# Weighing the expert rows on ScalarE and adding them on GpSimd, in a new order of all engines

**Profiler page.** The page is one execution under the profiler, slowest core; times in us unless marked ns, Lnnn a source line. Parts: engine busy times, 40 slices in busy tenths (PEclk is TensorE's granted clock), DMA queues, the critical chain, the costliest instruction groups (busy, mean ns, idle before and its releaser), DMA issues.

```text
span 1516.9 us, 19541 instructions
## 1 busy us (share of the span) xinstructions
PE 1118.7 (74%) x6049; PEld 867.6 (57%) x6049; DVE 1257.8 (83%) x1530; ACT 799.7 (53%) x1626; POOL 764.1 (50%) x596
## 2 busy tenths in 40 slices
PE   4476687968878797867969696784977878597734
PEld 2335475856657575655747475572755657475632
DVE  4634989898987998878988989696789998799975
ACT  3424466575646565464656656373545657365321
POOL 2073433365654455375455445647724545554683
PEclk9966798999989998888989899797989989899867
DMA  7333232342525252241423334152332516242111
GB/s 214 99 99 94 56 107 76 102 130 57 148 63 150 56 153 78 81 139 53 149 78 109 87 101 120 39 163 74 114 98 56 147 44 180 53 136 79 32 38 35
DMA packets 111559, 147.40 MB, mean 97 GB/s; under 512 B 15776, under 2 KB 85088, under 8 KB 110944
## 3 DMA queue, kind: packets, MB, share of 16 engines
q1 hardware_dynamic: 102240, 125.15, 27.6%
q0 software_dynamic: 8192, 16.79, 3.4%
q10 hardware_dynamic: 1024, 4.20, 2.1%
HBM read 113.95 MB, written 32.14 MB: 96 GB/s over the span
## 4 chain that ended last, share of the span: by engine, by line
PE 51%; POOL 13%; issue 12%; ACT 11%; DVE 10%; DMA 2%; SPq 1%; ACTq 0%; DVEq 0%; POOLq 0%
PE ps_t L739 8%; PE ps_r L788 8%; PE ps_h L660 7%; PE ps_f L668 6%; PE ps_q L739 6%; PE ps_t L746 4%; POOL prod L1276 3%; PE ps_k L726 3%; POOL rows_in L1302 3%; POOL got L1317 3%; POOL sqx L1267 2%; ACT hid L1124 2%; DVE pat L1697 1%; POOL prod L1284 1%; DVE xy L1489 1%
## 5 line engine op out<-in xcount | busy, mean ns | idle before, releaser
L1284 POOL TENSOR_TENSOR prod<-expo,vT 128x512 f32<-128x512 f32 x192 | 237.1, 1269 | 138.4 <-DVE u L1697 98.0
L788 PE MATMUL ps_r<-sqx,mats 128*128 128x512 f32 x256 | 163.8, 773 | 186.1 <-POOL sqx L1267 164.7
L1276 POOL TENSOR_TENSOR prod<-kq 128x1024 f32<-128x1024 f32 x64 | 150.0, 2366 | 291.7 <-ACT kq L1059 291.6
L1124 ACT ACTIVATE hid<-ps_h,w_tile 128x128 f32<-128x128 f32 x624 | 178.0, 370 | 145.7 <-PE ps_h L660 144.5
L660 PEld LDWEIGHTS ps_h<-turned,w_tile 128*128 128x128 f32 x1248 | 173.3, 208 | 79.1 <-issue 54.2
L1697 DVE TENSOR_REDUCE pat<-prod 128x128 f32<-128x2048 f32 x96 | 217.1, 2276 | 0.5
L660 PE MATMUL ps_h<-turned,w_tile 128*128 128x128 f32 x1248 | 182.4, 293 | 39.5 <-issue 19.9
L788 PEld LDWEIGHTS ps_r<-sqx,mats 128*128 128x128 f32 x256 | 54.2, 235 | 244.5 <-POOL sqx L1267 170.2
L1267 POOL TENSOR_TENSOR sqx<-sqx,sqy 128x512 f32<-128x512 f32 x64 | 87.3, 1384 | 204.6 <-ACT sqy L1039 143.7
L1673 DVE TENSOR_TENSOR prod<-expo,ps_v 128x2048 f32<-128x2048 f32 x80 | 180.7, 2280 | 7.8 <-PE ps_t L739 6.3
L1668 DVE TENSOR_TENSOR prod<-ps_q,kq 128x1024 f32<-128x1024 f32 x128 | 150.4, 1216 | 38.4 <-PE ps_q L844 21.4
(11 more groups left out here) (267 smaller groups left out, 2130.8 us busy)
## 6 DMA issues: line engine op xcount, KB each, us to landing
w_tile<-w_cat SPq DMA_DIRECT2D x156, 514.0 KB
x_tile<-rows_in SPq DMA_DIRECT2D x156, 64.0 KB, 2.8
rows_out<-turned SPq DMA_DIRECT2D x156, 64.0 KB
rows_in<-u SPq DMA_DIRECT2D x2, 2496.0 KB, 11.9
yacc<-in_L_attn_query_dram SPq DMA_DIRECT2D x16, 256.0 KB, 4.3
out_dram<-yacc SPq DMA_DIRECT2D x16, 256.0 KB, 3.1
x_sb<-in_L_attn_query_dram SPq DMA_DIRECT2D x11, 256.0 KB, 4.2
b_tile<-b_parts SPq DMA_DIRECT2D x156, 0.8 KB
```

The source lines that it names most:

```text
L788: nc.tensor.matmul(ps_r[:, bank, :], m, sqx[:, g, :], start=True, stop=True).then_inc(sig.sem, 1)
L1124: act.activation(hid[:, n % 2, c, :], ps_h[:, c, :], ACT.Gelu, bias=w_tile[:, n % WS, HID + HC * C + c:HID + HC * C + c + 1]).then_inc(hid ...
L1276: last = pool.tensor_tensor(set_of(2, part), q, other, ALU.mult)
L1284: last = pool.tensor_tensor(dst[:, at], w[:, at], v[:, at], ALU.mult)
```

**Timings so far.**

| | us |
|---|---|
| median of 3 runs (lowest, highest) | 1520.07 (1517.04, 1521.86) |
| the profiled execution, its time | 1518.64 |
| its span in the profile | 1516.9 |
| TensorE busy (matmul) | 1118.7, 74% |
| VectorE busy | 1257.8, 83% |
| ScalarE busy | 799.7, 53% |
| GpSimd busy | 764.1, 50% |

**Reference program.**

```python
xn = layernorm(x)                                      # x: 16 x 512 x 128
# attention per token: 8 heads x 16 channels
q, k, v = split(xn @ W_qkv.T + b_qkv)
qq, kq, vq = (z / norm(z) * exp(1j * phases) for z in (q, k, v))
q_ent, k_ent = entangle(qq), entangle(kq)              # depth 3, head i controls head i+1
coh = exp(1j * angle(sum(vq, heads)))
for c in range(4):
    pattern = einsum("bsid,bsjd->bsij", conj(qa), ka)  # qa, ka: q_ent, k_ent scaled by circuit c
    scores = abs(pattern * exp(1j * w[c])) ** 2 / 4
    amps = sqrt(softmax(scores) + 1e-12)
    co = einsum("bsij,bsjd->bsid", amps * cos(angle(sum(scores))), vq) * coh
    final += softmax(logits)[c] * clip(abs(co), 1e-6, 1) * exp(1j * angle(co))
attn = real(final) @ W_out.T + b_out
# mixture of 8 experts, the best 2 for each token
s, idx = top_k(xn @ Wg, 2); g = softmax(s)
ffn = sum(g[i] * (gelu(xn @ W1[e_i] + b1[e_i]) @ W2[e_i] + b2[e_i]) for i in (0, 1))
out = x + attn + ffn
```

**Modification.** ScalarE multiplies the gathered rows by their gates in place (weigh_rows), and GpSimd adds the two sets to the output (add_rows), where VectorE did both in one instruction for each tile and choice (combine). The calls on all four engines are put in a new order: on TensorE the key operands of a tile come ahead of the circuit mixing, and the scores ahead of the last growth; on GpSimd the first gather heads the step and the others come before the second sum of squares; ScalarE's and VectorE's calls are permuted to match.

```diff
@@ -412,7 +412,8 @@
         hidden_ready = signal("hidden_ready", HC)
-        added_step = signal("added_step", 2 * T)
+        added_step = signal("added_step", 2)
+        rows_weighed = signal("rows_weighed", 2 * T)
 
...
@@ -859,42 +860,42 @@
                 if exists(k):
-                    k_operands(k, 1)
+                    q_operands(k, 1)
                 if routed is not None:
...
                     sum_rows(routed)
+                if exists(k):
+                    k_operands(k, 1)
+                tiles(k, 0, 1)
+                if exists(k):
+                    k_operands(k, 2)
                 if routed is not None:
                     rank_rows(routed)
-                if exists(k):
-                    q_operands(k, 1)
-                tiles(k, 0, 1)
-                if exists(k):
-                    k_operands(k, 2)
                 tiles(k, 1, 2)
...
                     q_operands(k, 2)
-                tiles(k, 2, 3)
+                if exists(k):
+                    k_operands(k, 3)
                 if exists(o):
...
                     mix_circuits(o)
-                tiles(k, 3, 4)
+                tiles(k, 2, 3)
                 if exists(n) and exists(k):
                     control_tiles(n)
+                tiles(k, 3, 4)
+                if exists(k):
+                    q_operands(k, 3)
                 if exists(n) and exists(k):
                     target_tiles(n)
-                if exists(k):
-                    q_operands(k, 3)
                 if exists(o):
                     turn_m(o)
-                if exists(k):
-                    k_operands(k, 3)
-                tiles(k, 4, 5)
                 if exists(o):
                     project_out(o)
+                tiles(k, 4, 5)
                 if exists(n):
...
@@ -908,6 +909,8 @@
                 tiles(k, 5, 6)
+                if exists(j):
+                    score(j)
                 if exists(n):
...
@@ -919,8 +922,6 @@
                     k_operands(n, 0)
-                if exists(j):
-                    score(j)
                 if exists(k):
...
@@ -929,18 +930,18 @@
                     project(far, [0, 1])
-                tiles(k, 7, 8)
-                if exists(far):
-                    project(far, [2])
                 if exists(n):
...
                     q_operands(n, 0)
-                if exists(k):
-                    sums(k, ("weighted", 3))
+                tiles(k, 7, 8)
+                if exists(far):
+                    project(far, [2])
                 tiles(k, 8, 9)
...
                     project(far, [3])
+                if exists(k):
+                    sums(k, ("weighted", 3))
                 tiles(k, 9, None)
...
@@ -1137,6 +1138,16 @@
 
+            def weigh_rows(k):
+                g, at = k // GROUP, combine_order.index(k)
+                act.wait_ge(got_landed.of(at), got_landed.value(at))
+                act.wait_ge(gates_step.sem, gates_step.value(g))
+                for choice in range(2):
+                    for t in range(T):
+                        tile = k % GROUP * T + t
+                        act.activation(got_at(at)[:, choice, t, :], got_at(at)[:, choice, t, :], ACT.Copy,
+                                       scale=gates[:, g % GS, choice, tile:tile + 1]).then_inc(rows_weighed.sem, 1)
+
             def copy_out(k):
...
@@ -1165,54 +1176,58 @@
                 o, n, j, far, routed = k - 1, k + 1, ln_block(k), k + 2, routed_group(k)
+                if exists(k):
+                    copy_tile(k, 1)
                 if routed is not None:
                     copy_sums(routed)
-                if exists(k):
-                    copy_tile(k, 1)
-                if exists(k):
-                    copy_v(k)
-                tiles(k, 0, 1)
                 if exists(o):
                     abs_sign(o, 3)
+                tiles(k, 0, 1)
+                if exists(n) and exists(k):
+                    norm_sqrt(n)
+                if exists(k):
+                    copy_v(k)
                 if routed is not None:
                     router_softmax(routed)
-                tiles(k, 1, 2)
+                if exists(k):
+                    copy_tile(k, 2)
                 if exists(j):
                     ln_sd(j)
-                if exists(n) and exists(k):
-                    norm_sqrt(n)
-                if exists(k):
-                    copy_tile(k, 2)
+                tiles(k, 1, 2)
+                if exists(k):
+                    copy_tile(k, 3)
                 tiles(k, 2, 3)
-                tiles(k, 3, 4)
                 if exists(n) and exists(k):
                     control0(n)
-                if exists(k):
-                    copy_tile(k, 3)
-                tiles(k, 4, 5)
+                tiles(k, 3, 4)
                 if exists(o):
...
                     control1(n)
+                if exists(n) and exists(k):
+                    pass_first(n)
+                tiles(k, 4, 5)
                 if exists(j):
                     layer_norm(j)
-                if exists(n) and exists(k):
-                    pass_first(n)
                 if exists(o):
                     copy_out(o)
+                if exists(n):
+                    turn(n)
+                if exists(n):
+                    control2(n)
+                if exists(k):
+                    score_exp(k)
+                if exists(n):
+                    pass_last(n)
                 if exists(j):
                     copy_xT(j)
-                if exists(n):
-                    turn(n)
-                if exists(k):
-                    score_exp(k)
-                if exists(n):
-                    control2(n)
-                if exists(n):
-                    pass_last(n)
                 tiles(k, 5, 6)
...
                     amplitude(k)
+                for b in combined_at.get(k, [])[0:1]:
+                    weigh_rows(b)
+                for b in combined_at.get(k, [])[1:]:
+                    weigh_rows(b)
                 if exists(k):
...
@@ -1224,10 +1239,10 @@
                 tiles(k, 8, 9)
-                if exists(k):
-                    abs_sign(k, 1)
                 if exists(far):
                     copy_proj(far, [3])
+                if exists(k):
+                    abs_sign(k, 1)
                 tiles(k, 9, None)
...
@@ -1319,6 +1334,15 @@
 
+            def add_rows(k):
+                at = combine_order.index(k)
+                pool.wait_ge(attn_added.sem, attn_added.value(k))
+                for choice in range(2):
+                    pool.wait_ge(rows_weighed.sem, rows_weighed.value(at, (choice + 1) * T))
+                    if choice == 1:
+                        pool.wait_ge(added_step.sem, added_step.value(at, 1))
+                    tt(yacc[:, k % YS], yacc[:, k % YS], got_at(at)[:, choice], ALU.add, added_step)
+
             def scatter_part(k, part):
...
@@ -1331,27 +1355,32 @@
                 o, n = k - 1, k + 1
+                for b in gathered_at.get(k, [])[0:1]:
+                    gather(b)
                 if exists(k):
...
                 scatter_part(k, 0)
-                for b in gathered_at.get(k, [])[0:1]:
-                    gather(b)
                 if exists(k):
...
                     sum_squares(n, sq1_ready, sum1_ready)
+                for b in gathered_at.get(k, [])[1:3]:
+                    gather(b)
                 scatter_part(k, 1)
...
                     sum_squares(n, sq2_ready, sum2_ready)
-                for b in gathered_at.get(k, [])[1:3]:
-                    gather(b)
+                scatter_part(k, 2)
                 if exists(k):
                     products(k, ("weighted", 4))
+                for b in combined_at.get(k, [])[0:1]:
+                    add_rows(b)
+                if exists(k):
                     products(k, ("weighted", 5))
-                scatter_part(k, 2)
+                if exists(k):
+                    products(k, ("weighted", 6))
+                for b in combined_at.get(k, [])[1:]:
+                    add_rows(b)
                 scatter_part(k, 3)
-                if exists(k):
-                    products(k, ("weighted", 6))
                 for b in gathered_at.get(k, [])[3:]:
...
@@ -1777,20 +1806,6 @@
 
-            def combine(k):
-                g, at = k // GROUP, combine_order.index(k)
-                dve.wait_ge(got_landed.of(at), got_landed.value(at))
-                dve.wait_ge(gates_step.sem, gates_step.value(g))
-                dve.wait_ge(attn_added.sem, attn_added.value(k))
-                for choice in range(2):
-                    for t in range(T):
-                        if choice == 1:
-                            dve.wait_ge(added_step.sem, added_step.value(at, t + 1))
-                        tile = k % GROUP * T + t
-                        dve.scalar_tensor_tensor(yacc[:, k % YS, t, :], got_at(at)[:, choice, t, :],
```

(116 more changed lines are left out.)

**Forecast.** Steady stages were taken as bounded by VectorE's ordered work (90% busy) and its waits for other engines; 1520 - 27 - 12 - 12 + 2 = 1471, plus 7 us for new waits, gave 1478 us, range 1452 to 1510.

**Effect.** The kernel now needs 4.6% less time.

| | before | after |
|---|---|---|
| median of 3 runs, us | 1520.07 | 1448.31 (1447.65 to 1450.96) |
| ratio, 95% interval | | 0.9535 (0.9504 to 0.9566) |
| span of the profiled execution | 1516.9 | 1446.6 |
| VectorE busy / idle in the span | 1257.8 / 259.1 | 1221.7 / 224.9 |
| granted clock of TensorE | 0.881 | 0.908 |

A forecast was written before the change was run, and what follows sets the result against it.

The forecast's parts named there:

- The gathers: Steps 6 and 10: GpSimd's first gather at the head, ahead of the scatter, gives back about 6 us each, 12 us.
- The work taken off VectorE: 128 expert-row additions, 39 us, leave VectorE; 27 of 37 us counted as gained, since part hid waits.
- The scores: VectorE's 25.1 us wait for router scores before its third weighted product; scores ahead of last growth matmuls save 12 us.
- The new order of everything else: Earlier key operands may shorten waits before pattern products, others open: net zero; 7 us allowed for new waits.
- The end: Last block's rows are scaled after the output copy, then added: 2.19 us become about 4.5, 2 us lost.
- The way to the other side: Scalings and additions feed VectorE, TensorE late: 4 us in each of 16 stages, no gain, about 1535 us; slower 0.14.

**Why the prediction missed the size.**

Forecast were 1478 us (1452 to 1510) and a gain of 42 us; the kernel took 1448.31, below that range, a gain of 72. The direction was right, the size was not. Of the 30 us that are missing, 18 are the gathers; the other 12 are what is left of larger errors that partly cancel, in the moved work, the scores and the rest of the order.

**The main cause.** The largest cause that the runs show, and the part that gained most when it was tried alone, is the place at which GpSimd issues its gathers, the indirect DMAs that fetch the expert rows. Moved alone in the kernel before they took it from 1521 to 1489 us, and put back alone in the kernel after they cost it 32 us (1448 to 1480), about 30 us by the ratios. The other 40 us are the move of the additions and the new order of the other calls together: alone the move took 1512.1 us, 8.5 us less than before, and beside the moved gathers the new order without the move is worth 7 us; with both there are another 25 us, which neither has. The granted clock of TensorE rose as well: 0.902 to 0.908 in three executions of the kernel after, 0.879 to 0.895 in eleven of the kernel before. With the move alone, times of 1507.4 to 1509.9 us came with clocks of 0.889 to 0.893, and 1514.3 to 1516.7 us with 0.877 to 0.884. No run separates what the clock gives from what the waits give, so its share stays open.

**The gathers, priced at 12 us, are worth 30.** This is the step that was mis-sized most clearly. It counted only the first gather of steps 6 and 10, at 6 us each, which held up the sum of squares that TensorE's growth matmuls need; VectorE's two waits there were 7.5 and 10.3 us, and fell to 0.6 and 1.0 us. The second gather of a step was left out: it stood ahead of the weighted products, and VectorE waited 7.3 us behind it in steps 5, 9 and 13 and 7.5 us in step 15. The three of 7.3 us fell to 0.3 us, and step 15 instead grew by 8 us. The row that tells of it, 40.6 us of VectorE's idle time for GpSimd's products, the largest of all, was on the page and not followed up. With the gathers moved alone it went from 40.6 to 21.0 us, and the wait for the growth matmuls from 32.4 to 14.6.

**The work taken off VectorE, priced at 27 us, is worth 8.5 or 33.** The forecast let 10 of the 37 us hide waits. In the old order that was too little: with the move alone VectorE's busy time fell by 31 us and its idle time rose by 26.5. In the new order it was underrated, because the additions would not have cost 39 us there but 63 (58.5 and 4.4): put back on VectorE, they run while GpSimd sums its squares, and are held up by it. The extra gain of move and order together is on VectorE's side one of busy time. Beside the moved gathers, the new order raises VectorE's busy time by 19.8 us if the additions are there (1260.8 to 1280.6) and lowers it by 9.4 us if they are not (1231.1 to 1221.7), a difference of 29 us; its idle time falls either way, by 27.7 and 20.3 us. That this collision comes from ScalarE making the squares ahead of the exponentials (575.56 against 578.86 us in step 5 of the kernel after; in the kernel before the exponentials came first, at 586.67, and the squares at 588.28) is read from the traces and was not tried by itself.

**The scores, priced at 12 us, are worth nothing.** The 25.1 us of VectorE's waits vanished from the profile. With the scores alone put back VectorE waited 16.0 us for them, and the kernel took 1447.85 against 1448.31 us. VectorE's idle time was the same with and without that wait (225.0 and 224.9 us). With the scores computed early, the last growth matmuls come later on TensorE: VectorE waited 16.0 us for them and not 9.3, and the rest came up in waits for key copies, for the first norm and for a TensorE sum.

**The new order of everything else, priced at a loss of 7 us, is worth 7 or 33.** The forecast put its gains at nothing and allowed 7 us for new waits. New waits did open, 30.3 us more for key copies and 25.4 us for exponentials. But the order as a whole gave back 7 us without the move and 33 with it. Which of its calls does so stays open: of the order only the gathers, which are not in these 33 us, and the scores, which are worth nothing in them, were tried alone. One place can be read from the traces: a wait of 9.0 us behind twelve scatters that stood ahead of the last weighted product on GpSimd. It is there in the kernel before, and at 8.3 to 9.0 us with the additions, the gathers or both moved. With the new order, which puts four of these scatters ahead of the three products and eight behind them, no wait for a weighted product is over 5.0 us.

**The end, priced at 2 us lost, cost 1.7.** From the last output copy to the last addition it took 2.9 us before (1511.19 to 1514.11) and 4.6 us after (1436.44 to 1441.00). Timeline of the kernel after (start us, us), ScalarE's copy, its scalings, GpSimd's sums, the store:

```profile
1436.44 0.60 ACT L1153 ACTIVATE yacc<-ps_t 128x512 f32<-128x512 f32 x1 [2.59 <-PE ps_t L765]
1436.93 2.43 ACT L1148 ACTIVATE xnT<-xnT,gates 128x128 f32<-128x128 f32 x8
1438.34 2.66 POOL L1282 TENSOR_TENSOR yacc<-yacc,xnT 128x512 f32<-128x512 f32 x2 [3.18 <-ACT xnT L1148]
1441.03 0.37 SPq L536 DMA_DIRECT2D out_dram<-yacc  x1
```

GpSimd's first sum waits for four of the eight scalings only, so the two engines overlap.

**The way to the other side, priced at about 1535 us.** It does not add up as told: 4 us in each of 16 stages are 64 us, and with no gain from the removed work they give about 1562 us; 1535 is the sum with the 27 us kept in. It did not come either way: the waits for ScalarE's key copies and exponentials grew by 56 us over all stages, and the waits that fell outweighed them.

**What to carry to other kernels.**

An engine at half load can still set the pace: look for long items that nobody needs soon, here 10 us of indirect DMAs, which stand ahead of short ones that the busiest engine waits for, and put them where the engine waits anyway. Rank a change by the largest rows of the busiest engine's waits, step by step, and not by their sum alone: a wait that comes back elsewhere when its cause moves, as that for the scores did, is worth nothing, whatever its total. What a moved instruction saves depends on what runs beside it, so price it in the order that it leaves and in the one that it enters.

**What the runs showed of the hardware.**

Some of VectorE's instructions and GpSimd's elementwise instructions hold each other up, and the one that comes later waits. VectorE's product with the signs (128x2048, two operands in SBUF) takes 2.29 us alone and 4.3 us when GpSimd's product is still running. Timeline of the kernel after, step 6 to 7 (start us, us):

```profile
705.77 5.66 POOL L1291 TENSOR_TENSOR prod<-kq 128x1024 f32<-128x1024 f32 x2 [12.39 <-ACT kq L1060]
708.00 1.22 DVE L1797 TENSOR_SCALAR u<-u 128x2048 f32<-128x2048 f32 x1
709.25 4.32 DVE L1518 TENSOR_TENSOR u<-u,u_sgn 128x2048 f32<-128x2048 f32 x1
```

GpSimd's pair ends at 711.43 us, and VectorE's product 2.14 us later, at 713.57. The clipping ahead of it, with one operand in SBUF, takes 1.22 us here, and the pair of GpSimd 5.66 us. In the kernel before it is the other way round (start us, us):

```profile
824.33 4.66 POOL L1276 TENSOR_TENSOR prod<-kq 128x1024 f32<-128x1024 f32 x2 [11.65 <-ACT kq L1059]
827.31 2.75 DVE L1768 TENSOR_SCALAR u<-u 128x2048 f32<-128x2048 f32 x1 [0.64 <-ACT u L1107]
```

There the clipping starts 0.7 us later against the pair, ends 1.07 us after it and takes 2.75 us, and the pair takes 4.66. So the new order pays some 23 us in the product with the signs (38.7 to 61.9 us), and gets 10 us back in the clipping (34.9 to 24.8). The moved additions are not the reason: with them back on VectorE, in the new order, that product still took 58.9 us.
